# Attention and feed-forward kernel: the products with 16 rows of contraction get operands of 128 rows

## The edit

The four operands that had 16 or 48 partitions (`bq_rep`, `wqhT`, `wo_sum`, `khT`) get 128, and the values product takes all 128 partitions of `vh_tile` in place of 16 of them. GpSimd fills the five tiles with zeros at its start, and the engines that write the 16 live rows wait for that. The 16-row matmuls become 128-row matmuls with the same number of columns; the added rows are zero on both sides.

```diff
-        bq_rep = sb("bq_rep", [HD, P])
+        bq_rep = sb("bq_rep", [P, P])
...
-        wqhT = sb("wqhT", [HD, D])
+        wqhT = sb("wqhT", [P, D])
...
-        wo_sum = sb("wo_sum", [V_AT + HD, D])
-        khT = sb("khT", [HD, B * SK])
+        wo_sum = sb("wo_sum", [P, D])
+        khT = sb("khT", [P, B * SK])
...
             nc.gpsimd.memset(mags[:, :], 0.0).then_inc(gaps_zeroed, 1)
+            nc.gpsimd.memset(bq_rep[:, :], 0.0).then_inc(rows_zeroed, 1)
+            nc.gpsimd.memset(wqhT[:, :], 0.0).then_inc(rows_zeroed, 1)
+            nc.gpsimd.memset(wo_sum[:, :], 0.0).then_inc(rows_zeroed, 1)
+            nc.gpsimd.memset(khT[:, :], 0.0).then_inc(rows_zeroed, 1)
+            nc.gpsimd.memset(vh_tile[:, :, :, :], 0.0).then_inc(rows_zeroed, 1)
             pool.wait_ge(gaps_zeroed, 3)
+            pool.wait_ge(rows_zeroed, 5)
...
             def copy_values(n):
                 act.wait_ge(kv_maxed, n + 1)
                 act.wait_ge(khT_copied, n + 1)
+                act.wait_ge(rows_zeroed, 5)
...
             def copy_keys(n):
                 dve.wait_ge(pe_kv, n + 1)
-                nc.vector.tensor_scalar(khT[:, n * HALF:(n + 1) * HALF], Y[n][0:HD, :],
+                dve.wait_ge(rows_zeroed, 4)
+                nc.vector.tensor_scalar(khT[0:HD, n * HALF:(n + 1) * HALF], Y[n][0:HD, :],
...
             def copy_kq_heads():
                 dve.wait_ge(pe_kq_heads, 1)
+                dve.wait_ge(rows_zeroed, 2)
...
             def bias_bounds():
                 dve.wait_ge(loaded["biases"], 48)
                 dve.wait_ge(consts, 5)
-                nc.vector.tensor_scalar(bq_rep[:, :], ones[0:HD, :], bq_col[:, :], None,
+                dve.wait_ge(rows_zeroed, 1)
+                nc.vector.tensor_scalar(bq_rep[0:HD, :], ones[0:HD, :], bq_col[:, :], None,
...
             def copy_wo_b1():
                 dve.wait_ge(pe_wo_b1, 1)
+                dve.wait_ge(rows_zeroed, 3)
...
                     last = nc.tensor.matmul(V_bank[n][:, m * D:(m + 1) * D],
-                                            vhT[V_AT:, 2 * n + m, :, :].rearrange("p h t -> p (h t)"),
-                                            wo_sum[V_AT:, :], start=True, stop=True)
+                                            vh_tile[:, 2 * n + m, :, :].rearrange("p h t -> p (h t)"),
+                                            wo_sum[:, :], start=True, stop=True)
```

More of the change, by code:

```diff
@@ L175, in xattn_ffn_kernel @@
         gaps_zeroed = sem("gaps_zeroed")
+        rows_zeroed = sem("rows_zeroed")
         sel_ready = sem("sel_ready")
@@ L1076, in copy_kq_heads @@
                 dve.wait_ge(pe_kq_heads, 1)
+                dve.wait_ge(rows_zeroed, 2)
                 nc.vector.tensor_copy(wkvh[:, :, 0:HD], Y[3][:, D:D + KD * HD]
                                       .rearrange("p (k h) -> p k h", k=KD)).then_inc(kq_heads_copied, 1)
-                nc.vector.tensor_copy(wqhT[:, :], Y[3][0:HD, 0:D]).then_inc(kq_heads_copied, 1)
+                nc.vector.tensor_copy(wqhT[0:HD, :], Y[3][0:HD, 0:D]).then_inc(kq_heads_copied, 1)
             def copy_ctxT(h):
@@ L1111, in copy_wo_b1 @@
                 dve.wait_ge(pe_wo_b1, 1)
-                nc.vector.tensor_copy(wo_sum[V_AT:, :], Y[2][V_AT:V_AT + HD, 0:D]).then_inc(wo_copied, 1)
+                dve.wait_ge(rows_zeroed, 3)
+                nc.vector.tensor_copy(wo_sum[V_AT:V_AT + HD, :], Y[2][V_AT:V_AT + HD, 0:D]).then_inc(wo_copied, 1)
                 nc.vector.tensor_copy(b1_col[:, :], Y[2][:, D:D + C]).then_inc(b1_copied, 1)
@@ L1117, in magnitudes_w @@
                 dve.wait_ge(wo_copied, 1)
-                for col, src, at in ((2, wqhT[:, :], 0), (3, wo_sum[V_AT:, :], V_AT)):
+                for col, src, at in ((2, wqhT[0:HD, :], 0), (3, wo_sum[V_AT:V_AT + HD, :], V_AT)):
                     nc.vector.tensor_reduce(mags[at:at + HD, col:col + 1], src, AX.X, ALU.max,
```

## The computation

```python
# x (16, 512, 256), ctx (16, 64, 256), D = 256, HD = 16
xn = layernorm(x)
qh = (xn @ Wq) @ wq_h + bq_h          # (16, 512, 16)
kh = (ctx @ Wk) @ wk_h + bk_h         # (16, 64, 16)
vh = (ctx @ Wv) @ wv_h + bv_h
scores = where(mask, -1e9, qh @ kh.T / sqrt(16))
out = tile(softmax(scores) @ vh, 16)  # (16, 512, 256)
x = x + out @ Wo
h = gelu(layernorm(x) @ bw1.T + b1)   # bw = mean|w| * sign(w), 1024 wide
return x + h @ bw2.T + b2
```

## Where the time went without the edit

| | before |
|---|---|
| time, median of 3 runs | 320.63 us (318.83 to 321.3) |
| profiled execution, its own time | 320.09 us |
| its span in the profile | 317.9 us |
| TensorE busy in the span | 295.7 us (93%) |
| VectorE busy | 254.2 us (80%) |
| ScalarE busy | 273.2 us (86%) |
| GpSimd busy | 226.7 us (71%) |
| mean granted clock of TensorE | 0.948 |

### One profiled run, no edit

How to read it: one execution, slowest core, us unless ns; L and a number is a source line. 1 busy time by engine, 2 the same in 40 slices (tenths; PEclk the granted TensorE clock), 3 DMA queues, 4 the chain that set the end, 5 groups by cost and what they waited for, 6 DMA issues and landing times.

```text
span 317.9 us, 6186 instructions
## 1 busy us (share of the span) xinstructions
PE 295.7 (93%) x2055; PEld 202.9 (64%) x2055; DVE 254.2 (80%) x578; ACT 273.2 (86%) x463; POOL 226.7 (71%) x364
## 2 busy tenths in 40 slices
PE   5789968759999999999999999999999999999994
PEld 4544745527676767676767676766676666667773
DVE  1479899969889989898989898968995867847353
ACT  2348976969999999999999999999999999898760
POOL 2068774978869999999999999975675648492431
PEclk9996558599999999999999999999999999999998
DMA  7595764984544757474757574717360806324211
GB/s 223 195 373 149 130 121 111 181 168 89 122 89 81 203 98 187 109 187 114 170 114 182 104 180 41 183 36 168 50 149 0 151 14 137 59 76 99 102 66 66
DMA packets 85183, 40.33 MB, mean 127 GB/s; under 512 B 77464, under 2 KB 80672, under 8 KB 85152
## 3 DMA queue, kind: packets, MB, share of 16 engines
q1 hardware_dynamic: 84240, 39.90, 54.0%
q10 hardware_dynamic: 912, 0.05, 0.2%
HBM read 12.80 MB, written 8.39 MB: 67 GB/s over the span
## 4 chain that ended last, share of the span: by engine, by line
PE 77%; DVE 8%; DMA 6%; POOL 3%; SPq 2%; ACT 2%; issue 2%; ACTq 0%; POOLq 0%; DVEq 0%
PE psZ L1466 34%; PE psY L1451 34%; PE psW L1427 4%; PE psW L1407 3%; DMA ctx_sb<-in_ctx 3%; DMA xT_lo<-w_sb 1%; DMA sgn1T<-h_hi 1%; POOL xh L494 1%; DVE st_raw L812 1%; DVE ctxT L852 1%; SPq L362 1%; POOL rstd L486 1%; PE psZ L1255 1%; PE psW L1255 1%; DVE x L935 1%
## 5 line engine op out<-in xcount | busy, mean ns | idle before, releaser
L945 DVE SCALAR_TENSOR_TENSOR h_lo<-psY,h_scale,h_hi 128x1024 f16<-128x1024 f32 x64 | 81.6, 1276 | 42.6 <-ACT h_hi L662 42.4
L1466 PE MATMUL psZ<-sgn2T,h_hi 128*128 128x256 f16 x512 | 113.5, 273 | 0.0
L1466 PE MATMUL psZ<-sgn2T,h_lo 128*128 128x256 f16 x512 | 113.5, 273 | 0.0
L1451 PE MATMUL psY<-xT_hi,sgn1T 128*128 128x512 f16 x256 | 97.1, 379 | 4.2 <-DVE h_lo L945 2.3
L1451 PE MATMUL psY<-xT_lo,sgn1T 128*128 128x512 f16 x256 | 97.0, 379 | 0.0
L653 ACT ACTIVATE psY<-psY,b_col,alpha1x 128x512 f32<-128x512 f32 x128 | 91.2, 747 | 6.7 <-PE psY L1451 5.4
L534 POOL TENSOR_TENSOR w_sb<-w_sb,x1b 128x256 f32<-128x256 f32 x62 | 45.3, 761 | 46.4 <-DVE w_sb L959 46.4
L662 ACT ACTIVATE h_hi<-psY,h_scale 128x1024 f16<-128x1024 f32 x64 | 71.1, 1111 | 4.3 <-PE psZ L1466 0.4
L1466 PEld LDWEIGHTS psZ<-sgn2T,h_hi 128*128 128x128 f16 x512 | 50.1, 98 | 9.6 <-issue 0.8
L1466 PEld LDWEIGHTS psZ<-sgn2T,h_lo 128*128 128x128 f16 x512 | 50.1, 98 | 8.9
L523 POOL TENSOR_TENSOR x1b<-x,b_bc 128x256 f32<-128x256 f32 x64 | 44.8, 732 | 2.0
(11 more groups left out here) (165 smaller groups left out, 425.2 us busy)
## 6 DMA issues: line engine op xcount, KB each, us to landing
out_x<-w_sb SPq DMA_DIRECT2D x15, 512.0 KB, 3.2
x_in<-in_x SPq DMA_DIRECT2D x4, 512.0 KB, 6.7
ctx_sb<-in_x SPq DMA_DIRECT2D x4, 512.0 KB, 3.9
w_sb<-in_L_ffn_w SPq DMA_DIRECT2D x2, 1024.0 KB, 7.6
wkq<-in_x SPq DMA_DIRECT2D x4, 512.0 KB, 4.5
ctx_sb<-in_ctx SPq DMA_DIRECT2D x1, 1024.0 KB, 9.0
wvv<-in_x SPq DMA_DIRECT2D x2, 512.0 KB, 3.8
vh_tile<-in_x SPq DMA_DIRECT2D x2, 512.0 KB, 4.4
```

Source lines behind the costliest of these rows:

```text
L945: nc.vector.scalar_tensor_tensor(out=h_lo[q][:, :, :], in0=psY[q % 2][:, :, :], scalar=h_scale[:, :], in1=h_hi[q][:, :, :], op0=ALU.mult, ...
L1451: last = nc.tensor.matmul(psY[q % 2][:, c % 2, :], sgn1T[:, c, k, :], part[b % 2][:, :, k, :], start=(n == 0), stop=(n == 2 * KD - 1))
L1466: last = nc.tensor.matmul(Z[n][:, (j % 2) * D:(j % 2 + 1) * D].rearrange("p (k t) -> p k t", k=KD), part[q][:, u, j * P:(j + 1) * P], sgn2 ...
```

## Timing with the edit

The kernel now needs 0.94% more time.

| | before | after |
|---|---|---|
| time, median of 12 runs | 320.01 us (318.83 to 322.86) | 323.24 us (321.84 to 324.71) |
| ratio of after to before, 95% interval | | 1.0094 (1.0067 to 1.012) |
| profiled execution: its own time, its span | 320.09, 317.9 us | 324.22, 322.4 us |
| mean granted clock | 0.948 | 0.966 |
| TensorE busy | 295.7 us | 292.7 us |

The kernel is 0.9% slower, some 3 us, although TensorE is busy for 3 us less, at a higher clock.

What follows compares the result with a forecast made beforehand. It took VectorE, and the sign-turning DMA behind transposes VectorE feeds, to bound the prologue, not TensorE. Gain of 0 to 0.8 us, taken as 0.4, and no cost on the path gave 320.2 us, range 318.0 to 321.6.

Steps and rivals of the forecast that it cites:

- Few live rows let the clock fall, 128 rows keep it up.: Prologue: 16-row products run at clock 0.50; 128 rows keep it up, so these and scores between take about half as long.
- TensorE doesn't set the end of the prologue, so its gain is worth 0 to 0.8 us.: Prologue: VectorE is almost fully busy; of TensorE's regained time at most 0.2 us plus some of 0.6 us reaches the end.
- other ScalarE work: Prologue: work ahead of the ScalarE copy for which VectorE waits 0.6 us; some of that wait was counted as gain.
- The cost lies off the path: the fills fit into GpSimd's idle 11.39 us, and the loop is unchanged.: GpSimd's start: zeroing 3,712 new columns takes at most 4.5 us, within 11.39 us idle; the loop already has full clock.
- The strongest way to end slower: the fuller products hold the clock down, 324 us.: Loop start: first 4 us or so of feed-forward products run at 0.50, adding about 3 us; slower by over 1%: 0.06.

## Review

### Why the prediction was wrong

It forecast 320.2 us, at most 321.6; the kernel took 323.24 us, 0.94% more than before (ratio 1.0094, 1.0067 to 1.012).

**Main cause: GpSimd is held up in two stages, which cost some 1.2 and 1.6 us.** In the prologue, faster products let VectorE reach its split of batch 2 (the operation, with two SBUF operands, that makes the second f16 part of a normed batch) while GpSimd was still in the norm of batch 3. The norm grew from 2.16 to 3.38 us, and ScalarE and VectorE stood behind it. With one wait that lets the norm finish first, it took 2.33 us and the kernel 321.75 us, a ratio of 1.0057 (1.0032 to 1.0081). In the loop and at the end, the cost is that of the five fills and a wait, six instructions ahead of all of GpSimd's later work. A short pause moved with them, GpSimd's reciprocal root of a variance slid into another such split (1.88 us in place of 1.16), and TensorE lost 1 us at 160 us; a second pause, of 1.13 us, fell into GpSimd's last two additions, on which the kernel's end waits. Five fills of four columns in the kernel before, and a wait for them, with nothing else of the change, cost a ratio of 1.0049 (1.001 to 1.0088). With the fills on VectorE and the one wait, the 128-row products ran at 0.9988 (0.9954 to 1.0022) of the kernel before.

The steps, one by one:

- *Few live rows let the clock fall, 128 rows keep it up.* This held where the products run: with 128 rows the clock stayed at 1.00 (2.4 GHz) from 24 to 36 us, with 16 rows and all else equal it was 0.50 (1.2 GHz) from 28 to 36 us. Behind them the clock fell again, and it was at 0.50 when the first feed-forward products came: ScalarE got the first result 1.97 us after they began, in place of 1.13. That this comes from the 128 rows is not shown. With 16 rows and the zeros kept, the first products ran at 0.50 too and the result came after 1.96 us; and the one profiled execution of the kernel before has a mean clock of 0.948, as high as the highest of the 55 executions of it that ran beside the experiments (0.931 to 0.948), so the 1.00 at the start of its loop may not be usual.
- *TensorE doesn't set the end of the prologue, so its gain is worth 0 to 0.8 us.* The first half was right. The step that failed is the "so": the regained time was taken to be worth nothing or a little, and the sum had no term for what an engine that comes earlier then runs beside. VectorE came to its split of batch 2 1.13 us earlier (34.28 against 35.41 us), GpSimd to its norm of batch 3 only 0.58 (32.47 against 33.05), so the split ran into the norm, and the regained time turned into a loss of 1.2 us. The trace of the kernel before shows how narrow that was: the split began 0.20 us after the norm's end. It also shows where the chain was left off: the "other ScalarE work" ahead of the copy that VectorE waits for was a rounding that had itself waited 0.32 us for that norm, so VectorE's wait of 0.6 us hung on GpSimd; it became 2.4 us.
- *The cost lies off the path: the fills fit into GpSimd's idle 11.39 us, and the loop is unchanged.* They did fit, in 3.35 us. But their cost was sized by their length, zero on the path, and it is their number that cost about 1.6 us: in the loop, over 120 us later, and at the end of the span. This term, put at nothing, is the second step that failed.
- *The strongest way to end slower: the fuller products hold the clock down, 324 us.* The time was nearly met, but by luck, as the mechanism was another. The first feed-forward products did run at 0.50, but the fuller products had run at full clock, and with added products that kept TensorE busy ahead of the loop the clock stayed at 1.00 from 56 to 72 us. Nor is this the main loss: the ratio with those added products was 1.0066 (they can cost up to 1.3 us themselves), and with the clock low again but both GpSimd causes removed it was 0.9988.

Open remain the clock's own share (0.84 us by the rows of one execution each, not separated by the runs) and why the signs of the feed-forward weights, turned by a DMA issued at 61.03 us, landed 5.16 us later in place of 4.36, while the issuing instruction itself took 2.37 us in place of 1.31. The latter is not tied to the 128 rows: with 16 rows and the zeros kept they landed after 5.14 us. That GpSimd's pauses are fetches of its program is argued, not shown: the packets of one instruction queue are 15 before and with the fills on VectorE, and 16 in every kernel with the five extra fills on GpSimd.

### What to carry to other kernels

Ask of a faster engine not only what it will wait for, but what it will now run beside: a VectorE operation with two operands in SBUF that lands in GpSimd's work can cost its whole length there. Where the order of the two lists leaves a margin of tenths of a microsecond, a wait that fixes the order is cheaper than the luck of it. And a setup instruction on an engine that is nearly full in the loop isn't free because the engine is idle when it runs; put it on an engine whose list has room.

### What the runs showed of the hardware

- **A VectorE operation with two SBUF operands and a GpSimd operation hold each other up.** A VectorE split of 1.22 us that began 0.22 us ahead of GpSimd's reciprocal root (128 by 4) lengthened it from 1.02 to 1.88 us; where the root had begun 0.20 us ahead of the split (129.83 against 130.03 us), it took 1.16 us. With such small leads either can lose: an operation of the norm that began 0.21 us ahead of the split took 1.77 us in place of 0.55 (kernel after, 34 us), and one that began 0.19 us ahead took its 0.55 us while the split took 1.43 us in place of 1.21 (kernel before, 89 us). The Trainium skill, "SBUF — State Buffer", section "SBUF: two separate sides", says that the two engines share a pair of ports under an exclusive lock, kept for the whole instruction by whichever starts first, and counts VectorE operations with two SBUF inputs among its users. The trace agrees on the whole length, the norm's 1.22 us more against the split's 1.21; on who starts first it agrees in the second of the last two cases and not in the first, as far as the recorded starts tell.
- **A pause moves with the number of instructions.** 0.43 us within the loop and 1.13 us at the end, in all kernels with six more GpSimd instructions, at the same two places. The Trainium skill, "Runtime: NRT & Kernel Launch", section "Instruction fetch mechanics", says that each engine streams its program in blocks and that crossing one is mostly hidden; here it would not be, if these pauses are such crossings, which no run here shows.
- **Rows of the operands and the clock.** With 16 rows (and the zeros kept) the clock granted from 28 to 32 us was 0.50, although TensorE was busy for all of the 4 us; with 128 rows and nothing else changed it was 1.00, with TensorE busy for 3.26 of 4 us.
